# Embedding stage of an eight-core transformer kernel: finer text groups, merged patch and weight loads, a second DMA queue, split smoothing

## The edit

- The text arrives in four groups (6, 6, 5 and 5 tiles) instead of two, on the queue of SyncE, with the first attention weights between groups 0 and 1 and the own text behind group 1. From the second group on, the running maximum takes in the last tile of the group before, so that one text tile is transposed at the end instead of two.
- Patches and patch weights are laid out as one array by the host; each of the six chunks is one load, issued by ScalarE on a second DMA queue. The small parameters are one load, also from ScalarE.
- The copies of the image tokens out of PSUM no longer stand behind the second half of the text, but behind text group 1.
- The parameters' sigmoid is computed with an exponential and a reciprocal. The table for the logarithm is loaded at the end of the embedding stage instead of at the start of the attention stage.
- In the attention stage ScalarE scales the inputs, and VectorE the weights in two parts, of which the first (512 of 960 columns) is enough for the first matmuls. The wait for the projection weights no longer includes the other attention weights.
- Dummy matmuls: 24 for 30 at the start, 26 for 36 in the attention stage, and 18 new ones around the last transposes.

```diff
@@ -101,8 +101,9 @@
     KC = KP // 128
     with k.phase() as ctx:
 
-        xp = mw.wo[:, 0:KC * BALL * NP_ // D, :].rearrange("p a d -> p (a d)").rearrange("p (c n) -> p c n", c=KC)
-        wp = k.sb(ctx, "wp", [128, KC, D])
+        NE_ = BALL * NP_ + D
+        emb = mw.wr[:, :, :, :].rearrange("p c i n -> p (c i n)")[:, 0:KC * NE_].rearrange("p (c n) -> p c n", c=KC)
+        xp, wp = emb[:, :, 0:BALL * NP_], emb[:, :, BALL * NP_:NE_]
...
-        cut = NTT // 2
-        TEXT0, TEXT1, IMAGE, OWN = range(4)
-        groups = ((0, cut, TTP), (cut, NTT, TTP), (NTT, NST, 128), (NST, NST + NTILE, TP))
+        TEXT = (0, 1, 2, 3)
+        IMAGE, OWN = 4, 5
+        edges = (0, 6, 12, 17, NTT)
+        groups = tuple((edges[g], edges[g + 1], TTP) for g in TEXT) + ((NTT, NST, 128), (NST, NST + NTILE, TP))
...
             @block.sync
             def _(sp):
                 sp.dma_start(k.ident[:, :], a["c_ident"]).then_inc(unit_in, 16)
-                mw.load_small(sp)
                 txt = a["txt"].rearrange("b l d -> (b l) d").rearrange("(p t) d -> p t d", t=NTT)
-                sp.dma_start(tok[0:TTP, 0:cut, :], txt[:, 0:cut, :]).then_inc(text_in[0], 16)
-                for c in range(KC):
-                    rows = slice(c * 128, (c + 1) * 128)
-                    sp.dma_start(xp[:, c, :], a["patches"][rows, :]).then_inc(chunk_in[c], 16)
-                    sp.dma_start(wp[:, c, :], a["tokWT"][rows, :]).then_inc(chunk_in[c], 16)
-                sp.dma_start(bp[:, :], a["tok_b"]).then_inc(fixed_in, 16)
-                sp.dma_start(tok[0:TTP, cut:NTT, :], txt[:, cut:NTT, :]).then_inc(text_in[1], 16)
+
+                def text(g):
+                    at = slice(edges[g], edges[g + 1])
+                    sp.dma_start(tok[0:TTP, at, :], txt[:, at, :]).then_inc(text_in[g], 16)
+
+                text(0)
+                sp.dma_start(*aw.loads[0]).then_inc(weight_in[0], 16)
+                text(1)
                 for q in range(B):
                     for row, p, t, n in rows_of(q * L + NP_, NTXT):
                         sp.dma_start(k.H[p:p + n, t * D:(t + 1) * D], a["txt"][q, row:row + n, :]).then_inc(joined, 16)
+                text(2)
+                text(3)
+                sp.dma_start(*aw.loads[1]).then_inc(weight_in[1], 16)
                 loads(sp)
                 sp.wait_ge(ev, 1)
...
                 v.memset(k.x1[D1:D1 + 1, :], 1.0)
-                setup_vector(v)
 
                 done = {"stats": 0, "halved": 0}
 
                 def spread_of(g):
 
                     lo, hi, p = groups[g]
-                    if g in (TEXT0, TEXT1):
+                    if g in TEXT:
...
                 def largest(g):
 
-                    n = groups[g][1] - groups[g][0]
-                    v.wait_ge(normed[g], n)
-                    while n > 1:
-                        h = n // 2
-                        ins = v.tensor_tensor(size_of(g, slice(0, h)), size_of(g, slice(0, h)), size_of(g, slice(n - h, n)), ALU.max)
-                        n -= h
-                        if n > 1:
+                    lo, hi = (0, NPT) if g == IMAGE else groups[g][0:2]
+                    v.wait_ge(normed[g], hi - lo)
+                    if g in TEXT[1:]:
+                        lo -= 1
+                    while hi - lo > 1:
+                        h = (hi - lo) // 2
+                        top = size_of(g, slice(hi - h, hi))
+                        ins = v.tensor_tensor(top, top, size_of(g, slice(lo, lo + h)), ALU.max)
+                        lo += h
+                        if hi - lo > 1 or g in TEXT[:-1]:
                             ins.then_inc(halved, 1)
                             done["halved"] += 1
                             v.wait_ge(halved, done["halved"])
-                    ins.then_inc(am_ready, 1)
-
-                spread_of(TEXT0)
-                scale_of(TEXT0, 0)
-                spread_of(TEXT1)
-                scale_of(TEXT1, 1)
-                largest(TEXT0)
+                    if g in (TEXT[-1], IMAGE):
+                        ins.then_inc(am_ready, 1)
+
+                def largest_weight(c, n):
+                    v.wait_ge(weight_in[c], 16)
+                    v.tensor_reduce(k.wmax[0:n, c:c + 1], (aw.w0, aw.w1)[c][0:n, :], X, ALU.max, apply_absolute_value=True)
+
+                spread_of(0)
+                setup_vector(v)
+                scale_of(0)
+                largest_weight(0, 128)
+                spread_of(1)
+                scale_of(1)
+                largest(0)
+                spread_of(2)
+                scale_of(2)
+                largest(1)
                 spread_of(IMAGE)
-                scale_of(IMAGE, 2)
+                scale_of(IMAGE)
+                spread_of(3)
+                scale_of(3)
                 spread_of(OWN)
-                v.wait_ge(aw.w_in, 16 * len(aw.loads))
-                v.tensor_reduce(k.wmax[:, 0:1], aw.w0[:, :], X, ALU.max, apply_absolute_value=True)
-                scale_of(OWN, 3)
+                largest(2)
+                largest_weight(1, D1)
+                largest(IMAGE)
+                scale_of(OWN)
                 for t in range(NTILE):
                     v.tensor_scalar(xt[:, t, :], row_of(NST + t), mv[0:TP, NST + t, 0:1], rs[0:TP, NST + t:NST + t + 1],
                                     ALU.subtract, ALU.mult).then_inc(xt_ready, 1)
-                largest(TEXT1)
-                v.tensor_reduce(k.wmax[0:D1, 1:2], aw.w1[0:D1, :], X, ALU.max, apply_absolute_value=True)
-                largest(IMAGE)
+                largest(3)
                 v.wait_ge(turned, 1)
-                v.tensor_reduce(k.gmax[:, 0:1], k.PS[:, 4, 0:2 * TTP + 128], X, ALU.max)
-                v.tensor_reduce(k.gmax[0:D1, 1:2], k.PS[0:D1, 5, 0:2 * TTP + 128], X, ALU.max)
+                v.tensor_reduce(k.gmax[:, 0:1], k.PS[:, 4, 0:TTP + 128], X, ALU.max)
+                v.tensor_reduce(k.gmax[0:D1, 1:2], k.PS[0:D1, 5, 0:TTP + 128], X, ALU.max)
...
-                k.keep_busy(pe, 30)
+                k.keep_busy(pe, 24)
                 for c in range(KC):
-                    pe.wait_ge(chunk_in[c], 32)
+                    pe.wait_ge(chunk_in[c], 16)
...
-                def turn(at, g, c):
-                    p = groups[g][2]
-                    am = size_of(g, slice(0, 1))
+                def turn(at, tile, p, c):
                     pe.wait_ge(am_ready, at + 1)
-                    pe.transpose(k.PS[:, 4, c], am[:, 0, 0:128], k.ident[0:p, 0:p])
-                    return pe.transpose(k.PS[0:D1, 5, c], am[:, 0, 128:D], k.ident[0:p, 0:p])
-
-                turn(0, TEXT0, slice(0, TTP))
+                    pe.transpose(k.PS[:, 4, c], tile[:, 0:128], k.ident[0:p, 0:p])
+                    return pe.transpose(k.PS[0:D1, 5, c], tile[:, 128:D], k.ident[0:p, 0:p])
+
+                turn(0, mag[:, NPT - 1, :], 128, slice(0, 128))
                 for j in range(NTILE):
                     pe.wait_ge(xt_ready, j + 1)
                     pe.transpose(k.PS[:, 6, j * TP:(j + 1) * TP], xt[:, j, 0:128], k.ident[0:TP, 0:TP])
                     ins = pe.transpose(k.PS[0:D1, 7, j * TP:(j + 1) * TP], xt[:, j, 128:D], k.ident[0:TP, 0:TP])
                 ins.then_inc(x_turned, 1)
-                turn(1, TEXT1, slice(TTP, 2 * TTP))
-                turn(2, IMAGE, slice(2 * TTP, 2 * TTP + 128)).then_inc(turned, 1)
+                k.keep_busy(pe, 8, 0)
+                turn(1, tok[0:TTP, NTT - 1, :], TTP, slice(128, 128 + TTP)).then_inc(turned, 1)
+                k.keep_busy(pe, 10, 0)
 
             @block.scalar
             def _(act):
+                mw.load_small(act)
+                for c in range(KC):
+                    act.dma_start(emb[:, c, :], a["emb"][:, c, :]).then_inc(chunk_in[c], 16)
+                act.dma_start(bp[:, :], a["tok_b"]).then_inc(fixed_in, 16)
                 setup_scalar(act)
 
                 def root(g):
@@ -289,24 +313,30 @@
                     lo, hi, p = groups[g]
                     act.wait_ge(rs_ready[g], 1)
                     for x in range(lo, hi):
-                        act.activation(size_of(g, slice(x - lo, x - lo + 1))[:, 0, :], tok[0:p, x, :], ACT.Abs,
+                        at = x - lo if g == IMAGE else x
+                        act.activation(size_of(g, slice(at, at + 1))[:, 0, :], tok[0:p, x, :], ACT.Abs,
                                        scale=rs[0:p, x:x + 1], bias=nb[0:p, x:x + 1]).then_inc(normed[g], 1)
 
                 act.preload_act_table(ACT.Sqrt)
                 act.wait_ge(consts, 3)
-                root(TEXT0)
-                sizes(TEXT0)
-                root(TEXT1)
+                root(0)
+                sizes(0)
+                root(1)
+                sizes(1)
                 for m in range(NPT):
                     act.wait_ge(mm, m + 1)
                     act.activation(tok[:, NTT + m, :], k.PS[:, m, 0:D], ACT.Copy).then_inc(ev, 1)
-                sizes(TEXT1)
+                root(2)
+                sizes(2)
```

(93 more changed lines are left out.)

## What the kernel has to compute

```python
patches = x.reshape(B, C, h, 16, w, 16).transpose(0, 2, 4, 3, 5, 1).reshape(B, h * w, 768)
h = concatenate([einsum('bnd,ed->bne', patches, W) + b, txt], axis=1)
x = layernorm(h)
# attention 0: one scale per channel, from the maximum over ALL 32 sequences
global_max_x = abs(x).max(axis=(0, 1))
max_weight = abs(qkv_weight).max(axis=0)
channel_scale = round_ln_pow2(global_max_x ** 0.35 / max_weight ** 0.65)
qkv = (x / channel_scale) @ (qkv_weight * channel_scale).T + qkv_bias
```

## The kernel as it stood

| | us |
|---|---|
| median of three timed runs | 480.07 (477.51 to 541.89) |
| profiled execution, its own time | 479.12 |
| span of its slowest core (core 2) | 477.3 |
| spans of all cores | 473.3 to 477.3 |

### Profiler output for the unedited kernel

The page is one execution under the profiler, slowest core; times in us unless marked ns, Lnnn a source line. Parts: engine busy times, 40 slices in busy tenths (PEclk is TensorE's granted clock), DMA queues, the critical chain, the costliest instruction groups (busy, mean ns, idle before and its releaser), DMA issues. The chain is left out here.

```text
span 477.3 us, 8490 instructions; the slowest of 8 cores (473.3 to 477.3 us)
## 1 busy us (share of the span) xinstructions
PE 438.3 (92%) x3107; PEld 331.6 (69%) x3107; DVE 286.2 (60%) x675; ACT 247.9 (52%) x504; POOL 163.3 (34%) x120
## 2 busy tenths in 40 slices
PE   4903999999999999999999999999999989999995
PEld 3901678867777777777766656567867967788884
DVE  2367476555555555555567999969648565444443
ACT  4443345444444444444458966756254547566662
POOL 3000099000524666559302812240029010344430
PEclk9765899789999999999999999999999878999998
DMA  7930791002499999450030300000076000456500
GB/s 152 245 78 0 228 283 37 2 1 75 114 315 303 292 292 283 120 144 0 1 135 0 101 0 2 1 1 1 0 190 158 1 8 2 117 165 164 136 0 26
DMA packets 27150, 49.81 MB, mean 104 GB/s; under 512 B 4099, under 2 KB 20076, under 8 KB 26244
## 3 DMA queue, kind: packets, MB, share of 16 engines
q1 hardware_dynamic: 26980, 49.16, 36.9%
q10 hardware_dynamic: 128, 0.10, 0.1%
HBM read 48.92 MB, written 0.29 MB: 103 GB/s over the span
## 5 line engine op out<-in xcount | busy, mean ns | idle before, releaser
L1195 DVE TENSOR_TENSOR ex_lo<-PS,ex_hi 128x372 bf16<-128x372 f32 x108 | 58.9, 546 | 70.9 <-ACT ex_hi L1150 70.4
L818 POOL TENSOR_TENSOR ex_ul<-ex_f 128x1536 bf16<-128x1536 f32 (+1 forms) x18 | 39.2, 2178 | 136.5 <-DMA ex_fd<-ex_down_dram 136.5
L1100 PE MATMUL PS<-ex_fd,ex_hi 128*124 128x192 bf16 x324 | 80.5, 248 | 0.9 <-DVE ex_lo L1195 0.9
L1102 PE MATMUL PS<-ex_fd,ex_lo 128*124 128x192 bf16 x324 | 80.0, 247 | 0.0
L1101 PE MATMUL PS<-ex_dl,ex_hi 128*124 128x192 bf16 x324 | 78.9, 244 | 0.0
L1150 ACT ACTIVATE ex_hi<-PS 128x372 bf16<-128x372 f32 x108 | 51.9, 481 | 38.5 <-DVE PS L1181 37.0
L1079 PE MATMUL PS<-ex_xh,ex_f 128*128 128x372 bf16 x168 | 54.7, 326 | 0.9 <-issue 0.8
L1083 PE MATMUL PS<-ex_xr,ex_rl 128*128 128x372 bf16 x168 | 54.7, 326 | 0.0
L1082 PE MATMUL PS<-ex_xr,ex_f 128*128 128x372 bf16 x168 | 54.7, 326 | 0.0
L1080 PE MATMUL PS<-ex_xl,ex_f 128*128 128x372 bf16 x168 | 54.6, 325 | 0.0
L1081 PE MATMUL PS<-ex_xh,ex_ul 128*128 128x372 bf16 x168 | 54.6, 325 | 0.0
(11 more groups left out here) (312 smaller groups left out, 875.0 us busy)
## 6 DMA issues: line engine op xcount, KB each, us to landing
ex_f<-ex_up_dram SPq DMA_DIRECT2D x28, 384.0 KB, 8.4
ex_fd<-ex_down_dram SPq DMA_DIRECT2D x18, 576.0 KB, 10.1
ex_f<-ex_up_dram SPq DMA_DIRECT2D x10, 768.0 KB, 6.9
ex_f<-ex_up_dram SPq DMA_DIRECT2D x16, 192.0 KB, 5.0
mm_wr<-mm_wr_dram SPq DMA_DIRECT2D x1, 2304.0 KB, 15.2
mm_wi<-mm_wi_dram SPq DMA_DIRECT2D x2, 1024.0 KB, 12.5
tok<-txt_dram SPq DMA_DIRECT2D x2, 924.0 KB, 11.4
mm_wo<-mm_wo_dram SPq DMA_DIRECT2D x1, 1728.0 KB, 15.4
```

The costliest lines, as they stand in the source:

```text
L818: po.tensor_tensor(self.ul[:, h, :], self.f0[:, h, :], self.high(self.f0, h, every), ALU.subtract)
L1100: pe.matmul(y, hi[:, c % NB, t], dh, start=(c == 0 and j != 1), stop=False)
L1102: ins = pe.matmul(y, lo[:, c % NB, t], dh, start=False, stop=(c == IC - 1 and j != 0))
L1195: v.tensor_tensor(lo[:, c % NB, :], up_bank(n), hi[:, c % NB, :], ALU.subtract).then_inc(lo_ready, 1)
```

## Expected

In the first 53 us, data arrival and then VectorE were taken to set the end. Savings of 8.7 + 1.3 + 1.3 = 11.3 us off about 479 us gave 467.8 us, between 463 and 473.5.

## Measured

Change in run time: -0.47%.

The changed kernel takes 476.27 us (median of 20 runs) against 478.49 us: ratio 0.9953, 95% interval 0.9941 to 0.9965, so 2.2 us less and not 11.3. The profiled execution took 475.69 us. In some executions the cores of a die ran at a lower clock and took some per cent longer: the medians in this document are over all executions, the ratios and their intervals only over undisturbed ones.

A forecast was written before the change was run, and what follows sets the result against it.

The forecast's parts named there:

- The term for the embedding stage: First 53 us: reordered loads and finer groups end the stage at 38 us against 46.5, 8.7 us saved.
- the last text at 21 to 22 us: Embedding stage: the last text lands at 21 to 22 us, where its second half landed at 26.43 us before.
- the image tokens copied out at 23 us: Embedding stage: ScalarE's image copies come at about 23 us, some 7 us earlier.
- 12 us of VectorE's work: After the image copies: image, own and one text group's statistics, four maxima and final reduces, plus 2 to 3 us waits.
- 250 to 290: Load rate in GB/s assumed for the embedding stage, against 248 before; last patch chunk then at 19 to 20 us.
- patches and text delaying each other: Embedding stage, part of the strongest way to miss: the two queues share full DMA engines.
- its strongest way to end at 476 us: Shared DMA engines, ScalarE held by loads and colder TensorE leave only 3 us; chance within 2% was 0.29.
- held by issuing its eight loads: Embedding stage, part of the strongest way to miss: issuing eight loads holds ScalarE; no separate size given.
- the cold TensorE: Attention start, part of the strongest way to miss: after fewer dummies TensorE runs the first attention matmuls at 1.2 GHz.
- 1.3 us for the table load: Attention stage: the table load of 1.28 us leaves the path, 1.3 us in the sum.
- 1.3 us for the split smoothing: Attention stage, 50.11 to 52.30 us: half the weight columns, inputs on ScalarE; scaling falls to about 0.9 us, 1.3 us saved.
- the shorter row of dummies: Attention stage: dummy matmuls shortened to match the earlier start; no saving of their own in the sum.

The follow-up runs named there:

- the embedding part alone: Changed kernel with the attention stage, table load and dummies there put back as before: 478.40 us against 477.94, ratio 0.9996.
- The part alone: Kernel before with only the split smoothing, earlier table load and dummy matmuls of the change: 476.30 us against 478.74, ratio 0.9951.

## Afterwards

### Why the prediction was wrong

The prediction was 467.8 us: 8.7 us from the embedding stage and 2.6 us from the start of the attention stage. (The end of the stage at 38 us instead of 46.5 is 8.5 us, not 8.7; it changes nothing here.) Measured were 476.27 us, 2.2 us less than before.

**Main cause.** The term for the embedding stage failed. The prediction had the last text at 21 to 22 us, the image tokens copied out at 23 us, and behind that only 12 us of VectorE's work and 2 to 3 us of waits, so the end at 38 us. On the average of eight cores the copies came at 23.80 us, close to the forecast, but the last maximum ended at 43.84 us, 20.0 us behind them and not 15. Before the change it ended at 44.59, so the average core gained 0.75 us (the latest core 0.9: 46.49 to 45.58). All of the measured gain can be had without this part. With the smoothing split, table load and dummies alone the kernel took 476.30 us (ratio 0.9951), as with the full change (0.9953); with the embedding part alone 478.40 us (0.9996, interval 0.9978 to 1.0013), no measurable gain. Four things took the 8.7 us.

**The text did not come earlier.** The statistics of text group 2, the last but one of the four, start at 24.86 us on the average core; those of the whole second half started at 24.54 us before. VectorE had then waited 2.7 to 5.3 us for the group, on every core. Both kernels keep the DMA engines full. The windows of the kernel before on core 2, then of the changed one on core 5 (length, busy us of TensorE's matmuls, its weight loads, VectorE, ScalarE and GpSimd, then TensorE's clock, DMA share, GB/s):

```profile
4.00:24.00 20.00, 16.13 (x81) 14.62 (x79) 5.24 (x34) 9.16 (x22) 0.73 (x5) 0.83 0.99 232
```

```profile
4.00:24.00 20.00, 14.89 (x64) 12.87 (x62) 8.83 (x46) 9.95 (x24) 0.74 (x5) 0.74 0.99 247
```

A second queue adds no engine to a share of 0.99. The rate of these two cores differs by 6%, but they are different cores: over all eight it rose from 242 to 248 GB/s, by 3%, where the prediction had 250 to 290. And 0.49 MB of attention weights and the own text now stand ahead of text group 2. This trace agrees with the Trainium skill, page "DMA: Bandwidth & Descriptors", section "Issuing engines are not separate DMA queues": loads started by different engines run on the same 16 DMA engines, and starting them from several only saves the issuing time. With three of six patch chunks left out, group 2 was ready 2.7 us earlier although its queue was not touched; with groups 2 and 3 issued ahead of the own text, group 2 was ready at 20.3 us, but the image copies came 1.9 us later and the time was 476.9 us. Bytes can be traded between text and patches; the stage needs both. The prediction had named this, patches and text delaying each other on full DMA engines, as its strongest way to end at 476 us, and gave less than 2% of gain a chance of 0.29. Of the two other parts of that way, ScalarE was indeed held by issuing its eight loads, until 8.75 us on core 5, but VectorE still waited for text behind it; and the cold TensorE did not come (below).

**VectorE's work behind the arrival shrank by 1.7 us, not by 5.** The prediction counted one text group's statistics among the 12 us of work left. On core 1, where the copies came early, at 21.74 us, VectorE waited for text group 2 until 23.80 and ended at 42.52:

```profile
23.80 1.40 DVE L206 BATCH_NORM_STATS2 em_st<-tok 112x6 f32<-112x192 f32 x5 [4.85 <-DMA tok<-txt_dram]
```

```profile
23.80:42.52 18.72, 4.91 (x23) 3.67 (x24) 15.39 (x59) 9.59 (x21) 0.00 (x0) 0.56 0.03 11
```

That is 15.39 us of work and 3.3 us of waits. The kernel before spent 17.13 us busy in the 20.06 us behind its second half (core 2). So the new grouping took 1.7 us of work off the tail, where 12 us instead of 17.1 would have been about 5. The reason is in the program order: ten text tiles in two groups, the image and the own tiles all stand behind the wait for group 2, against eleven text tiles, the image and the own tiles before. The smaller groups also pay per operation: the maxima over text take 1.54, 1.74, 1.51 and 1.54 us (6.3 in all) where two groups of eleven took 2.73 and 2.72 (5.5). That this tail is the bound was tested: without the maxima over groups 1 and 2 (3.25 us) the stage ended 3.04 us earlier at the same arrivals, and the kernel took 472.7 us (ratio 0.9908).

**New dummy matmuls stood in the way.** The prediction did not count the 18 that the change puts around the last transposes. Eight of them run on TensorE just ahead of the last text tile's transposes, 1.91 us on core 1, so that VectorE's last reduces wait 1.55 us for the transposes on the average core. With the embedding part alone, without these dummies, they wait 0.73 us, and from the start of text group 2 to the last maximum it took 17.9 us on average instead of 19.0 (20.1 in the kernel before). The ten behind the transposes end later than the last maximum, and the logarithm of the next stage starts 0.3 us after them: 1.00 us after the last maximum on average, where the table load had started 0.26 us after it before. Whether the dummies give this back by keeping TensorE warm was not tested.

**The slowest core did not get what the average core got.** The time is that of the slowest core, 1.8 us above its span in every kernel here. The embedding part alone made the average core 1.5 us faster (473.85 to 472.38 us) and the slowest only 0.2 us (476.03 to 475.85). A reading of the traces, not tested by a run, is that the stage now follows the patches more. Before, ScalarE's copies stood behind the second half of the text, and came at 27.5 to 30.5 us on the eight cores; now they come when the patches do, at 21.5 to 27.8 us. With the image group put ahead of text group 2 this was plainest: stage ends from 40.4 to 45.7 us, average core 471.0, slowest 475.2, time 477.2 us. In five of the eight profiled executions of this document the slowest core is the one whose stage ended last, and in a sixth it shares that place. The prediction worked out one core, the slowest before, and took the gain for all.

**The attention part came out right in sum, not term by term.** The prediction had 1.3 us for the table load and 1.3 us for the split smoothing. From the last maximum to the first query matmul it took 6.52 us on the average core before and 4.31 after, 2.2 us less; on the slowest core of each trace 2.6 us less. The part alone gave 2.4 us of time. But of the 2.2 us only 0.6 are at the table load (from the last maximum to the logarithm, 1.56 us before and 1.00 after, for the reason just given) and 0.95 at the scaling (2.19 to 1.24 us). The other 0.7 us are the shorter row of dummies, which the prediction put at nothing. Before, on seven of the eight cores, the first query matmul followed the 36 dummies without a pause, and its scaled inputs had been ready for 0.2 to 1.3 us. That 2.6 us were forecast and found on the slowest core is partly luck. The 26 dummies of the changed kernel took 3.00 us on every core and ended at 49.22 us on core 5, and the first query matmul started at 49.51, at a granted clock of 1.00 (2.4 GHz) from 49.0 to 50.5 us: the feared cold TensorE did not happen.

**What stays open.** Whether shorter patch matmuls would narrow the distance between cores was not tried, nor whether another order of loads, tuned to both VectorE and ScalarE, would pay, nor the changed kernel without the 18 new dummies, or with the 36 old ones cut to 26 and nothing else. The spans of single cores also differ by stretches of lower TensorE clock late in the kernel (granted 0.87 from 360 to 400 us on core 5 of the changed kernel, 1.00 on core 2); no run here isolates these.

### What to carry to other kernels

Before crediting a second queue or a new order of loads, read the DMA share of the stretch. At 0.99, as here, a second queue gave 3% more rate and no earlier text; fewer bytes did bring it earlier, and so did moving its bytes ahead of others, at the price of what then came later. Then write down what the bottleneck engine must still do after the last arrival, group by group in its program order, once for the old kernel and once for the new; that difference, not the filled pause, is the gain. Look at what dummy matmuls stand in front of: one that TensorE must finish before work that is ready delays that work. With several cores, do it for the slowest one, and be wary of a change that lets a stage follow an arrival that varies from core to core.

### What the runs showed of the hardware that was not expected

Issuing a load can take the issuing engine much longer than the first ones suggest. In the changed kernel (core 5) SyncE's first four loads took 0.41 to 0.43 us each to issue. The six small loads of the own text, which follow three loads of about 0.5 MB while ScalarE's queue carries six of 0.36 MB, took 10.56 us together. In the kernel before, the same six took 4.93 us (core 5). The queue's own timeline, before and then after:

```profile
12.37 4.93 SPq L162 DMA_DIRECT2D H<-txt_dram  x6
```

```profile
2.60 10.56 SPq L167 DMA_DIRECT2D H<-txt_dram  x6
13.21 1.12 SPq L160 DMA_DIRECT2D tok<-txt_dram  x2
```

Text groups 2 and 3 were therefore issued only at 13.2 to 15.4 us on the eight cores. When they were put ahead, they were issued in 1.8 to 4.6 us together with group 1, and the own text's six loads took 11.4 to 13.7 us. Whether it is the loads in flight or the shape of these six that makes the issue slow, no run here separates.

Arrivals of the same loads in the same program differ widely between cores of one execution: the first image copy ranged over 6.3 us in the changed kernel (21.5 to 27.8 us). Part of such distances is TensorE's clock: in the kernel with half of the patch loads, 32 equal matmuls took 5.47 us on core 0, at a granted clock of 1.00 from 16 to 24 us, and 7.46 us on core 7, at 0.71.

Dummy matmuls cost twice as much where TensorE had been idle. On core 1 of the changed kernel it had idled for 14.9 us until 37.61 us; the eight dummies ahead of the last transposes then ran at a granted clock of 0.50 (1.2 GHz) and took 1.91 us. The 26 of the attention stage ran at 1.00 and took 3.00 us: 0.24 against 0.12 us each.
